# Selection matrices built two steps ahead in a three-layer graph kernel: order of VectorE's work around each step

### What does this kernel compute?

```python
h = jnp.maximum(_layernorm(x, axis=-1), 0.0)
...
for l in range(N_LAYERS):
    m1 = (h @ lin1_w[l].T)[src]
    out1 = _seg_mean(m1, dst, n)      # sum over edges by dst / count
    m2 = (h @ lin2_w[l].T)[dst]
    out2 = _seg_mean(m2, src, n)
    h = jax.nn.relu(h @ root_w[l].T + root_b[l] + out1 + out2)
    xs.append(h)
cat = jnp.concatenate(xs, axis=-1)
return cat @ final_w.T + final_b
```

### What was edited?

In both halves of the layers VectorE now builds the selection matrices of step n+2 in its step n, after two that are built before the loop. In the second half `match` also moves from behind `keep_products` (or `add_product`) to the head of the step. In the first gather `match` is built one step ahead, the next one-hot of the ranks is built ahead of reading the ranks, and the ranks are read in the step in which TensorE adds them up, not in the next one. The number of buffers and the work itself stay as they are.

```diff
@@ first_edges, VectorE
                 pr.zero(dve)
                 rk.second_start(dve)
+                pr.match(dve, 0, 0)
+                rk.one_hot(dve, 0, 0)
                 for n in range(HOTS):
+                    if n + 1 < HOTS:
+                        pr.match(dve, 0, n + 1)
                     for r in range(CG):
                         if ranks_at[r] == n:
-                            rk.one_hot(dve, r, r % 4)
-                    pr.match(dve, 0, n)
-                    for r in range(CG):
-                        if ranks_at[r] == n - 1:
+                            if r + 1 < CG:
+                                rk.one_hot(dve, r + 1, (r + 1) % 4)
                             rk.read(dve, r, r % 4)
-                for r in range(CG):
-                    if ranks_at[r] == HOTS - 1:
-                        rk.read(dve, r, r % 4)
                 rk.spots(dve)
@@ layer_steps, VectorE
                 pr.zero(dve)
+                pr.match(dve, 0, 0)
+                pr.match(dve, 0, 1)
                 for n in range(HOTS + 2):
                     if n < HOTS:
-                        pr.match(dve, 0, n)
+                        pr.match(dve, (n + 2) // HOTS, (n + 2) % HOTS)
                     if n >= LAG + 2:
                         add_root(n - LAG - 2)
                 for n in range(HOTS + 4):
+                    if n + 2 < HOTS:
+                        pr.match(dve, 1, n + 2)
                     if LAG + 4 <= n:
                         add_product(n - LAG - 4) if last else keep_products(n - LAG - 4)
-                    if n < HOTS:
-                        pr.match(dve, 1, n)
                     if LAG <= n < HOTS:
                         add_means(n - LAG)
```

### Where does the old version spend its time?

One profiled execution on the slowest core, in us unless ns is written; L12 is line 12 of the kernel. 1 busy time (PEld: TensorE's weight loads), 2 busy tenths in 40 slices (PEclk: granted clock), 3 DMA queues, 4 the chain that ended last, 5 costly groups with the idle time before them and its releaser, 6 DMA issues. The chain is left out here.

```text
span 4571.9 us, 67253 instructions
## 1 busy us (share of the span) xinstructions
PE 3634.6 (79%) x14649; PEld 2703.8 (59%) x14649; DVE 2447.9 (54%) x5069; ACT 1173.3 (26%) x3754; POOL 1998.3 (44%) x1771
## 2 busy tenths in 40 slices
PE   6632328888898978769998888899987879998877
PEld 1100005555444336558887666788866668888777
DVE  9946965555333678635743434267334333763333
ACT  0001202222222446623332111233311113333221
POOL 0004748882000037757777000777760017777400
PEclk9865555555555988858966666599566675985655
DMA  0003432221443569815824332277243332862432
GB/s 18 19 19 96 140 119 40 43 47 31 127 144 93 139 158 318 285 44 176 263 85 121 114 120 104 62 232 252 53 132 111 120 119 57 266 208 63 117 102 81
DMA packets 318020, 553.18 MB, mean 121 GB/s; under 512 B 89101, under 2 KB 89419, under 8 KB 317627
## 3 DMA queue, kind: packets, MB, share of 16 engines
q1 hardware_dynamic: 228155, 471.47, 31.4%
q0 software_dynamic: 78400, 52.30, 6.6%
q10 hardware_dynamic: 11200, 25.91, 2.1%
HBM read 267.89 MB, written 281.55 MB: 120 GB/s over the span
## 5 line engine op out<-in xcount | busy, mean ns | idle before, releaser
L765 POOL DMA_INDIRECT layer_msg<-m_tab,kept_other x1176 | 1267.1, 1077 | 1086.0 <-POOLq L92 727.0
L740 PE MATMUL layer_ps_ring<-layer_msg,layer_oh 128*128 x7140 | 1465.3, 366 | 322.7 <-DVE layer_oh L719 250.4
L740 PEld LDWEIGHTS layer_ps_ring<-layer_msg,layer_oh 128*128 128x128 f32 x7140 | 1341.1, 267 | 483.2 <-issue 405.7
L750 ACT ACTIVATE layer_mean<-layer_ps_ring,kept_inv 128x64 f32<-128x64 f32 x2400 | 523.4, 329 | 1921.8 <-PE layer_ps_ring L740 1914.4
L719 DVE TENSOR_TENSOR layer_oh<-kept_lanes,kept_match 128x1024 f32<-128x1024 f32 x450 | 547.6, 1219 | 445.6 <-PE layer_ps_ring L740 445.6
L336 POOL DMA_INDIRECT sorted<-early_pay,early_spot x196 | 207.7, 1060 | 670.3 <-POOLq L92 610.9
L978 DVE COPY layer_m<-layer_ps_w 128x512 f32<-128x512 f32 x200 | 138.1, 691 | 509.8 <-PE layer_ps_w L928 509.3
L336 POOL DMA_INDIRECT sorted<-attr_attr,early_spot x196 | 193.5, 987 | 430.3 <-POOLq L92 370.9
L765 POOL DMA_INDIRECT msg_own<-h_tab,early_other x196 | 318.7, 1626 | 104.4 <-issue 59.1
L928 PE MATMUL layer_ps_w<-kept_wt,layer_rows_t 128*128 128x256 f32 x800 | 346.8, 610 | 0.3 <-DVE layer_m L978 0.2
L740 PE MATMUL edges_ps_ring<-msg_own,edges_oh 128*128 x1190 | 266.2, 405 | 69.8 <-issue 44.6
(11 more groups left out here) (243 smaller groups left out, 4397.6 us busy)
## 6 DMA issues: line engine op xcount, KB each, us to landing
layer_y<-y_tab SPq DMA_DIRECT2D x200, 256.0 KB, 3.9
m_tab<-layer_m SPq DMA_DIRECT2D x100, 512.0 KB, 3.9
layer_turned_in<-t_tab SPq DMA_DIRECT2D x150, 256.0 KB, 3.9
y_tab<-layer_y SPq DMA_DIRECT2D x150, 256.0 KB, 2.8
z_tab<-layer_mean SPq DMA_DIRECT2D x150, 256.0 KB, 3.3
layer_z<-z_tab SPq DMA_DIRECT2D x150, 256.0 KB, 3.0
m_tab<-fin_m SPq DMA_DIRECT2D x50, 512.0 KB, 4.3
t_tab<-layer_rows_t SPq DMA_DIRECT2D x100, 256.0 KB, 3.0
```

What stands on the lines that cost most here:

```text
L740: add = self.nc.tensor.matmul(self.ring[:, bass.ds(place, D)], self.oh[:, hot % 3, q, :], msg[:, bass.ds(chunk, D)], start=False, stop=Tru ...
L750: last = self.nc.scalar.activation(to[:, j * D:(j + 1) * D], self.ring[:, bank + j * D:bank + (j + 1) * D], ACT.Copy, scale=self.k.inv[:, ...
L765: self.nc.gpsimd.indirect_dma_start(out=to(q), out_offset=None, in_=table, in_offset=bass.IndirectOffsetOnAxis(ap=index(q), axis=0), **({" ...
```

### How fast was the old version?

| | before |
|---|---|
| median of 3 runs | 4586.64 us |
| profiled execution | 4573.96 us |
| its span | 4571.9 us |
| TensorE (PE) busy | 3634.6 us, 79% |
| VectorE (DVE) busy | 2447.9 us, 54% |
| GpSimd (POOL) busy | 1998.3 us, 44% |
| mean granted TensorE clock | 0.685 |
| L740 in the layers: idle before its matmuls | 322.7 us, of it 250.4 us ended by VectorE's `layer_oh` (L719) |
| L719 in the layers: idle before | 445.6 us, ended by TensorE's L740 |
| L978 (copy of products): idle before | 509.8 us, 509.3 us of it ended by TensorE's L928 |

### Faster or slower?

The kernel now needs 11.7% less time.

The changed kernel takes 4050.18 us (median of 4 runs, 4049.88 to 4051.01) against 4584.22 us for the kernel before: a ratio of 0.8835, with a 95% interval of 0.882 to 0.885. The span of the profiled execution fell from 4571.9 to 4048.1 us, by 523.8 us, and the mean granted TensorE clock rose from 0.685 to 0.738.

The account below looks back on a forecast made before the run. It took TensorE's second-half wait for VectorE's copy, then `match`, as the bound, with a low clock. 345 us in two layers and 145 in the last made 490 at most; 465 taken, so 4120 us, between 4040 and 4335.

Parts of the forecast that it names:

- The wait goes because match runs under the product: Second half of the layers: TensorE's wait for `match` should go, 250 us over three layers.
- Had only the waits gone: Case in which the second halves lose the waits without the clock's gain: 4335 us, the range's upper end.
- The clock comes up in the first two layers: Second halves, first two layers: gapless at full clock, a step about 5.2 us, 345 us less for 50 steps in each.
- The last layer would warm only in part: Last layer's second half: 7.73 us a step to 4.8 at full clock, 145 us less, but perhaps only partly warm.
- The first half was counted with nothing: First half of the layers: no such wait, VectorE's step (29.23 of 40 us) still fits behind TensorE's; no gain or cost.
- The feared other side: Clock settles at 0.5 without pauses and `match` holds back `add_root` in first half: about 4620 us; slower given 0.04.
- The first gather, where nothing was expected: First gather: its order hardly changes, so nothing was counted for it.

### Why was the prediction right, and where its sizes were off?

**Main cause.** Before, in the second half of each layer, VectorE built the selection matrices of a step only after it had copied the product of the step before, so TensorE paused some 1.7 us in each of 50 steps (250.4 us in three layers); with these pauses its granted clock was low, a mean of 0.68 in the first two layers and 0.59 in the last. With the matrices built ahead of the copy the pause is gone and the mean clock is 0.95, 0.96 and 0.89. The second halves (first to last turn) went from 434.8, 433.8 and 374.0 us to 238.5, 237.2 and 221.7 us: 545 us less, which is more than the whole gain of 534 us in the medians.

**It is two effects, and each is shown.** In the second halves TensorE's idle time fell by 226 us (237 to 12), near the 250 us that the page before puts down to the pauses, and its busy time by 318 us (1004.6 to 686.3) with the same work: the matmuls ran faster at the higher clock, a product's record in 399 ns instead of 613 in the mean. That the low clock came with the pauses was tested in two ways. With `match` alone moved ahead of the copy, no work added, the mean clock was 0.95, 0.95 and 0.87. With the order of before and its pauses filled by two added wide matmuls a step it was 0.96, 0.97 and 0.91, and the kernel took 4370.2 us against 4584.7, though TensorE did more. The added matmuls (1.93 us a step) are longer than the pause that they fill, so the clock alone is worth at least 214 us; with some 290 us added in 150 steps and 204 us of idle time filled (237 to 33), I estimate about 300 us for it.

On the clock the Trainium skill ("TensorE: Matmul & The Clock Gate", Part 1) says that "the default state is throttled, and activity releases the throttle". The trace agrees for these steps: with short pauses they had a mean of 0.68 in the first two layers, without them 0.95 and 0.96.

**The wait goes because match runs under the product: right.** The prediction took the chain of copy, `match` and pair matmuls for what bounds the step, and VectorE's 15 of 40 us as room enough. TensorE's wait for the selection matrices fell from 250.4 to 8.9 us, and VectorE, busy 26 to 32 us of 40 in the shorter steps, is still not the limit. Had only the waits gone, it said, the kernel would have taken 4335 us; it took 4050.

**The clock comes up in the first two layers: right, the step a little too long.** It was taken over from the first half, where the same pair matmuls with a root product ran gapless at clock 1.00, 4.38 us a step, and the turn was added with 0.84 us: about 5.2 us. Over the 49 steps from the first turn to the last it came out at 4.87 and 4.84 us. The turn's 0.84 us were from rows at a low clock; its four records take 0.60 us now (25.3 us for 42 steps). And the step before, counted from records as 8.66 us, was 8.87 by the same 49 steps. Forecast 345 us less for the two layers, measured 393.

**The last layer would warm only in part: little of it came.** It was feared that its product, half as wide, would leave the clock lower. Its mean is indeed lower, 0.89 against 0.95 and 0.96, but a step took 4.52 us (221.7 us for 49), less than the 4.8 us estimated for the full clock. The second half lost 152 us; the forecast of 145 us, shaved by 25 us in the sum for this fear, needed no shaving.

**The first half was counted with nothing: mis-sized.** The prediction held that VectorE's step there (29 of 40 us) still fits behind TensorE's. Root products spread over 210 us a layer before and 220 us after, 30 us more in three layers. With building ahead in the second half alone the first halves were back at 211 to 212 us, 26 us less than in the changed kernel, and the kernel took 4034.4 us, 16 us less; the other 10 us are what building ahead gives back in the steps between the two kinds of work (108.5 us instead of 111.8 us a layer). So the cost is shown, its mechanism is not. No engine's wait accounts for the 10 us a layer on TensorE: what differs there is the weight loads' idle issue time (11.7 against 2.4 us in the second layer's first half) and a little in the pair matmuls' records (292 against 289 ns). The trace does show that VectorE now waits for TensorE ahead of `match` in each of these steps (63.5 us in 48 of them in the second layer, nothing before), so that the additions of the root products come later: in two steps read before and two after they ended 5.2 to 5.3 us ahead of the next root product into the same bank before the change, and 1.7 to 2.1 us after it. Whether that is the cause stays open.

**Where the number landed: in part luck.** The sum was short in the second halves (490 us at most, 465 taken, 545 measured) and left out the 30 us of the first halves, of which the steps in between gave 8 back. Without building ahead in the first halves the kernel takes 4032 to 4034 us, which is faster than the lower end of the forecast range, 4040 us; the measured 4050 us lies inside because a cost counted as nothing made up for gains that were sized too small.

**Distance or order.** The change builds two steps ahead and moves `match` to the head of the step in the second half. The order alone, with nothing built further ahead, gave 4032.1 us and second halves of 239.1, 238.4 and 221.4 us. Three buffers already let VectorE run ahead of TensorE; what held `match` back was its place behind a copy that waits for TensorE, and not that it was built too few steps ahead.

**The feared other side came only in small.** If the clock settled at 0.5 once TensorE no longer pauses, and `match` held back the additions of the root products in the first half, the kernel was to take about 4620 us. The clock did not: the mean of the second halves is 0.89 to 0.96. The additions are held back, by some 3 us in the steps read, and the first halves lost 30 us, not the gain. The first gather, where nothing was expected, stayed within some 2 us.

### What carries over to other kernels?

Where an engine's in-order list holds work that another engine needs next, put it ahead of anything that waits for that other engine: one moved block was worth 12% here (4032.1 against 4584.7 us), and look-ahead beyond it nothing. Price a recurring pause of TensorE not by its length alone: look in the same trace for a stage that runs the same matmuls without pauses, take the step from there, and the clock is in the price. Look-ahead where no wait stands is not free: in the first halves of these layers it cost 26 us, and the kernel 16.

### What did the runs show of the hardware?

Work added to TensorE made the program faster: 300 wide matmuls that nobody needs took 214 us off, because the pauses that they fill had cost clock (a mean of 0.68, 0.68 and 0.59 in the three second halves before, 0.96, 0.97 and 0.91 with them). And a high busy share on the page does not tell the clock: the steps with pair matmuls alone were busy for 36.58 of 40 us and had a granted clock of 0.51 after the change and 0.52 before, while the steps with root products, busy for 39.65 of 40 us, had 1.00; so a stage's clock is read from its own windows.
